# Reordered engine queues in the opening, the block steps and the last tile of a fused layer kernel

**Trace summary.** How to read it: one execution, slowest core, us unless ns; L and a number is a source line. 1 busy time by engine, 2 the same in 40 slices (tenths; PEclk the granted TensorE clock), 3 DMA queues, 4 the chain that set the end, 5 groups by cost and what they waited for, 6 DMA issues and landing times.

```text
span 586.5 us, 8477 instructions
## 1 busy us (share of the span) xinstructions
PE 561.8 (96%) x3270; PEld 490.0 (84%) x3270; DVE 392.9 (67%) x618; ACT 302.0 (51%) x512; POOL 81.5 (14%) x140
## 2 busy tenths in 40 slices
PE   2999999899999999999999999999999999999996
PEld 2898788788888888787865889999999999999995
DVE  6985999899789889734367886454564545645322
ACT  2978347747537743464676975443444434444100
POOL 5883041041012112222100000000000000000000
PEclk9999999999999999999999999999999999999999
DMA  8850025162442339588515698745543355433301
GB/s 313 309 178 36 37 85 164 52 201 73 144 143 73 108 115 304 173 266 282 188 55 125 164 251 189 162 144 133 155 137 109 111 140 168 122 107 82 99 36 73
DMA packets 51141, 85.17 MB, mean 145 GB/s; under 512 B 5163, under 2 KB 36267, under 8 KB 50974
## 3 DMA queue, kind: packets, MB, share of 16 engines
q1 hardware_dynamic: 50414, 80.44, 45.6%
q0 software_dynamic: 688, 4.19, 2.2%
HBM read 42.67 MB, written 31.47 MB: 126 GB/s over the span
## 4 chain that ended last, share of the span: by engine, by line
PE 73%; DVE 14%; ACT 5%; DMA 4%; issue 2%; SPq 1%; DVEq 0%; ACTq 0%
PE acc L1415 18%; PE acc L1417 17%; PE acc L1416 17%; PE side L1440 4%; PE tp L1415 3%; PE tp L1416 3%; PE tp L1417 3%; DMA taps<-kst 2%; PE tp L1392 2%; DMA m_nat<-in_L_attn_mask_dram 1%; PE side L1509 1%; DVE d_lo L1005 1%; DVE w_lo L1005 1%; PE side L1532 1%; DMA q_t<-d_t 1%
## 5 line engine op out<-in xcount | busy, mean ns | idle before, releaser
L1415 PE MATMUL acc<-w_hi,d_hi 128*128 128x512 f32 (+3 forms) x672 | 248.3, 370 | 4.0 <-DVE d_lo L1005 3.0
L1417 PE MATMUL acc<-w_hi,d_lo 128*128 128x512 f32 (+3 forms) x672 | 241.4, 359 | 0.0
L1416 PE MATMUL acc<-w_lo,d_hi 128*128 128x512 f32 (+3 forms) x672 | 240.8, 358 | 0.0
L1415 PEld LDWEIGHTS acc<-w_hi,d_hi 128*128 128x128 f32 x672 | 126.7, 189 | 22.5 <-issue 6.5
L1417 PEld LDWEIGHTS acc<-w_hi,d_lo 128*128 128x128 f32 x672 | 126.4, 188 | 18.9
L1416 PEld LDWEIGHTS acc<-w_lo,d_hi 128*128 128x128 f32 x672 | 126.7, 189 | 9.9
L774 ACT ACTIVATE kst<-side 128x512 f32<-128x512 f32 x32 | 18.9, 596 | 64.8 <-PE side L1440 57.1
L610 POOL TENSOR_TENSOR ltmp<-c_im,lead 128x1024 f32<-128x1024 f32 x12 | 29.9, 2488 | 156.1 <-DVE left L1134 156.1
L1028 DVE STREAM_TRANSPOSE dT<-q_t 128x1024 f32<-128x1024 f32 x20 | 46.0, 2302 | 3.5 <-DMA q_t<-d_t 3.0
L1417 PE MATMUL tp<-w_hi,d_lo 128*128 128x256 f32 x160 | 45.0, 281 | 0.0
L1415 PE MATMUL tp<-w_hi,d_hi 128*128 128x256 f32 x160 | 45.0, 281 | 0.0
(11 more groups left out here) (200 smaller groups left out, 850.2 us busy)
## 6 DMA issues: line engine op xcount, KB each, us to landing
q_t<-d_t SPq DMA_DIRECT2D x80, 128.0 KB, 3.4
out_dram<-h_t SPq DMA_DIRECT2D x19, 512.0 KB, 3.8
taps<-kst SPq DMA_DIRECT2D x16, 512.0 KB, 4.2
h_t<-taps SPq DMA_DIRECT2D x16, 512.0 KB, 3.3
mid_x<-h_t SPq DMA_DIRECT2D x16, 512.0 KB, 4.7
h_t<-mid_x SPq DMA_DIRECT2D x16, 512.0 KB, 5.2
m_nat<-in_L_attn_mask_dram SPq DMA_DIRECT2D x8, 512.0 KB, 7.4
w_nat<-in_L_attn_weight_dram SPq DMA_DIRECT2D x8, 512.0 KB, 5.4
```

What stands on the lines that cost most here:

```text
L1415: mm(dst, l_hi, r_hi, start=start, stop=False)
L1416: mm(dst, l_hi, r_lo, start=False, stop=False)
L1417: return mm(dst, l_lo, r_hi, start=False, stop=stop)
```

**Old kernel.**

| what | us |
|---|---|
| time, median of 3 runs (589.84 to 590.18) | 589.99 |
| the profiled execution's own time | 588.61 |
| its span in the trace | 586.5 |
| TensorE busy | 561.8 |
| VectorE busy | 392.9 |
| ScalarE busy | 302.0 |
| TensorE's first multiplication starts at | 8.22 |
| the first weight quarter starts at | 23.94 |
| GpSimd's last copy of `x` ends near | 48.5 |
| the first product of tile 2 starts at | 59.43 |

**Reference program.**

```python
h = K(log_dt, C=x, B, inv_A_real, A_imag, L=1024)   # 2 Re sum_n Cc exp(dtA l): (16, 128, 1024)
h = concatenate([h, txt], axis=1)                   # (16, 160, 1024), txt (16, 32, 1024)
w_masked = attn_w * repeat(block_sum(mask) > 0)     # blocks of 32x32 of a 1024x1024 weight
h = h + layernorm(h) @ w_masked.T
n = layernorm(h)                                    # seen as 8 batches of 320 rows
A_eff, B_eff = gate @ lora_A, gate @ lora_B         # one of 16 adapters for each batch, rank 32
h = h + n @ ffn_w + bias + (n @ A_eff.T) @ B_eff.T + (n @ A_sh.T) @ B_sh.T
```

**Patch.** Orders alone are changed. The text tile 0 is loaded ahead of the masks and handled first; transfers, ScalarE, VectorE and TensorE take the opening in another order, with some weight quarters cut in two. In steps with tables, and in step 14, the additions (`refine`) and the low part of the next tile come ahead of the factors or the sums. The low part of the shared adapter comes ahead of `refine`, with the statistics of a tile behind its high part. Two gating products go together at every second chunk. The last tile's lone columns are multiplied and added last.

```diff
-        UNITS = ["w0", "t0", "w1", "t1", ...
+        UNITS = ["t0", "w0", "w1", "t1", ...
# transfers
+            nat1(0)
             load_m(0)
+            load_m(1)
             load_w(0)
-            load_m(1)
             load_w(1)
+            load_m(2)
+            load_m(3)
+            nat1(1)
+            load_w(2)
+            load_w(3)
...
# ScalarE
+            hi_tile1(0)
             center(0)
             center(1)
             hi_weight(0)
-            hi_tile1(0)
...
                 if g == T1 - 4:
                     shared_hi()
+                    stats(g - 1)
...
-                if g < T1 - 2:
+                if g < T1 - 2 and g != T1 - 5:
                     stats(g)
# VectorE
             mask_weight(0)
+            mask_weight(1)
+            lo_tile1(0)
             mask_sums(2)
-            mask_weight(1)
             mask_sums(3)
             lo_weight(0)
             mask_weight(2)
-            lo_tile1(0)
+            lo_weight(1)
             mask_sums(4)
-            lo_weight(1)
             mask_weight(3)
...
                         tables(blocks[0] // QB)
-                        factors(blocks[0])
                         refine(g - 1)
                         lo_tile1(g + 1)
-                        sums(blocks[0])
+                        build(blocks[0])
...
                 elif g < T1 - 2:
+                    if g == T1 - 4:
+                        shared_lo()
                     refine(g - 1)
...
+                last = t == TILES - 1
+                if not last:
+                    lone()
                 dve.wait_ge(own, n_own[0])
                 V.tensor_tensor(h[:, own0:own0 + PAIR], side[...], h[:, own0:own0 + PAIR], ALU.add)
+                if last:
+                    dve.wait_ge(gemm_ok, t + 2)
+                    lone().then_inc(acc_free, 1)
# TensorE
+            tile_transposes(0)
             block_sums(0)
             block_sums(1)
             weight_tile(0)
-            tile_transposes(0)
             block_sums(2)
             weight_tile(1)
+            tile_transposes(1)
             block_sums(3)
-            tile_transposes(1)
+            quarter(0, 0, first)
+            block_sums(4)
             pe.wait_ge(m03_ok, 1)
             mode_transposes(0, 4)
-            block_sums(4)
             weight_tile(2)
-            quarter(0, 0)
+            quarter(0, 0, second)
...
-            quarter(1, 1)
             weight_tile(6)
-            quarter(0, 2)
+            quarter(1, 1, second)
+            quarter(1, 2)
             weight_tile(7)
-            quarter(1, 2)
-            quarter(0, 3).then_inc(gemm_ok, 1)
+            quarter(0, 2)
+            quarter(0, 3, first)
             pe.wait_ge(m45_ok, 1)
             mode_transposes(4, 2)
+            c_transposes(0)
+            quarter(0, 3, second).then_inc(gemm_ok, 1)
+            c_transposes(1)
+            c_transposes(2)
             tile_transposes(2)
-            for g in range(4):
-                c_transposes(g)
-            quarter(1, 3).then_inc(gemm_ok, 1)
+            c_transposes(3)
+            quarter(1, 3, first)
...
-                        b_gating(k)
+                        if k % 2:
+                            b_gating(k - 1)
+                            b_gating(k)
...
+                    up(g, (0, 1)).then_inc(gemm_ok, 1)
                     for n, k in enumerate(W2_ORDER):
                         product2(g, k, n, (2,))
-                    up(g).then_inc(gemm_ok, 1)
+                    up(g, (2,)).then_inc(gemm_ok, 1)
```

More of the change, by code:

```diff
@@ L254, in build_fusion_layer @@
         DIRECT = (0,)
-        UNITS = ["w0", "t0", "w1", "t1", "w2", "w3", "w4", "w5", "w6", "w7"] + [f"t{t}" for t in range(2, T1)]
+        UNITS = ["t0", "w0", "w1", "t1", "w2", "w3", "w4", "w5", "w6", "w7"] + [f"t{t}" for t in range(2, T1)]
         NALT = 10
@@ L377, in store_last @@
             def store_last(t):
-                own0 = PAIR * pair_of(t)
-                sp.wait_ge(rest_ok, t - T1 + 1)
-                sp.dma_start(out[t - T1 - NTXT, 0:H, 0:own0], h_t[BUF[t]][:, 0:own0]).then_inc(h_out[BUF[t]], 16)
+                sp.wait_ge(rest_ok, 1)
+                sp.dma_start(out[t - T1 - NTXT, 0:H, PAIR:D], h_t[BUF[t]][:, PAIR:D]).then_inc(h_out[BUF[t]], 16)
                 sp.wait_ge(acc_free, t + 1)
-                sp.dma_start(out[t - T1 - NTXT, 0:H, own0:D], h_t[BUF[t]][:, own0:D]).then_inc(h_out[BUF[t]], 16)
+                sp.dma_start(out[t - T1 - NTXT, 0:H, 0:PAIR], h_t[BUF[t]][:, 0:PAIR]).then_inc(h_out[BUF[t]], 16)
             def store_out(t):
@@ L396, in _ @@
             sp.dma_start(par[:, 1, N:XW], log_dt.rearrange("(h o) -> h o", o=1)).then_inc(par_in, 16)
+            nat1(0)
             load_m(0)
+            load_m(1)
             load_w(0)
-            load_m(1)
             load_w(1)
-            sp.dma_start(b_nat[:, :, :], B).then_inc(b_in, 16)
[L402 to L414, removed]
+            load_m(2)
[3 more added lines that the diff above has]
+            load_w(3)
+            load_m(4)
+            load_m(5)
+            load_w(4)
+            load_w(5)
+            load_m(6)
+            nat1(2)
+            sp.dma_start(x_nat[:, :, :, :], x.rearrange("c h n z -> h c n z")).then_inc(x_in, 16)
+            load_m(7)
+            sp.dma_start(b_nat[:, :, :], B).then_inc(b_in, 16)
+            load_w(6)
+            load_w(7)
             nat1(3)
@@ L789, in _ @@
             S.activation(par[:, 3, 0:N], par[:, 4, 0:N], ACT.Sin, scale=TWO_PI / 2).then_inc(sin1_ok, 1)
-            center(2)
             hi_weight(1)
@@ L793, in _ @@
             hi_tile1(1)
+            center(2)
+            spread(0)
             center(3)
-            spread(0)
             modes_out(0, 4, 0)
             hi_weight(2)
+            hi_weight(3)
+            center(4)
             mean(1)
-            center(4)
-            hi_weight(3)
+            hi_weight(4)
+            center(5)
             spread(1)
-            center(5)
-            hi_weight(4)
             center(6)
             hi_weight(5)
+            hi_weight(6)
             center(7)
@@ L808, in _ @@
             root(1)
-            hi_weight(6)
             hi_weight(7)
@@ L812, in _ @@
             modes_out(4, 2, 1)
+            waves(0, first=False)
             hi_tile1(2)
-            waves(0, first=False)
             def shared_hi():
@@ L1149, in _ @@
             mask_weight(2)
-            lo_tile1(0)
+            lo_weight(1)
             mask_sums(4)
-            lo_weight(1)
             mask_weight(3)
+            mask_sums(5)
             lo_tile1(1)
-            mask_sums(5)
             mask_weight(4)
             lo_weight(2)
+            mask_sums(6)
+            lo_weight(3)
+            mask_weight(5)
+            mask_sums(7)
+            mask_weight(6)
             dve.wait_ge(den_ok, 1)
             V.reciprocal(A(14), A(14)).then_inc(recip_ok, 1)
[L1160 to L1164, removed]
             lo_weight(4)
             mask_weight(7)
-            turns(0)
             lo_weight(5)
             lo_weight(6)
+            turns(0)
             lo_weight(7)
             newton(0)
-            for g in range(4):
-                c_out(g)
+            c_out(0)
+            newton(1)
+            c_out(1)
+            c_out(2)
             add_rows1(0)
-            newton(1)
+            c_out(3)
             lo_tile1(2)
-            for g in range(4, 8):
-                c_out(g)
+            c_out(4)
+            c_out(5)
             add_rows1(1)
+            c_out(6)
+            c_out(7)
             def split_fold(j):
@@ L1257, in _ @@
                     else:
-                        if blocks[0] % QB == 1:
+                        if blocks[0] % QB == 1 or g == 14:
                             refine(g - 1)
-                        build(blocks[0])
-                        if blocks[0] % QB != 1:
+                        factors(blocks[0])
+                        if g == 14:
+                            lo_tile1(g + 1)
+                        sums(blocks[0])
+                        if blocks[0] % QB != 1 and g != 14:
                             refine(g - 1)
@@ L1264, in _ @@
                             raw_turns(TURNS[g])
-                        lo_tile1(g + 1)
+                        if g != 14:
+                            lo_tile1(g + 1)
                         if g in TURNS:
@@ L1279, in _ @@
                 if g == T1 - 4:
-                    shared_lo()
                     lo_tile1(g + 1)
@@ L1323, in add_rows2 @@
                 V.tensor_tensor(h[:, two0:two0 + 2 * PAIR], acc[t % 2][:, HALF:D], h[:, two0:two0 + 2 * PAIR], ALU.add)
-                V.tensor_tensor(h[:, lone0:lone0 + PAIR], tp[t % 2][:, 0:PAIR], h[:, lone0:lone0 + PAIR], ALU.add)\
-                 .then_inc(rest_ok, 1)
+                lone = lambda: V.tensor_tensor(h[:, lone0:lone0 + PAIR], tp[t % 2][:, 0:PAIR], h[:, lone0:lone0 + PAIR], ALU.add)
+                last = t == TILES - 1
```

(69 more changed lines are left out.)

**Estimate beforehand.** TensorE, nearly saturated behind its first multiplications, was taken as the bound, so only its holes could be won: 4.6 + 2.0 + 1.2 + 1.3 = 9.1 us off 589.99, given back in part: 581.3 us, range 578.6 to 585.5.

**After the run.** Run time went down by 0.55%.

The kernel took 586.36 us (median of five runs, 586.02 to 587.39) against 589.99 us before: a ratio of 0.9945 with a 95% interval of 0.9932 to 0.9958, 3.6 us off. The forecast was 581.3 us, in a range of 578.6 to 585.5 us. The profiled execution took 586.27 us with a span of 584.1 us; the profiled execution before was itself 1.4 us under its median, so the two traces show 2.4 us of the 3.6.

A forecast was written before the change was run, and what follows sets the result against it.

The forecast's parts named there:

- the waits for low parts: Tile loop, steps with tables: TensorE's waits for `d_lo` should go, about 2.0 us of the 3.0.
- a block's factors: Tile loop: VectorE has no slack from 60 to 104 us, so some gain may return as a wait for these.
- The opening: Before the tile loop: tile 2's first product at 54.5 to 55 us instead of 59.4, 4.6 us.
- five operations less ahead of it: Opening, VectorE: second weight's low part, written at 20.70 us, has five things less ahead and is done near 19 us.
- The fear that VectorE's full queue would eat the lead: Loop, rival in the opening-alone run: VectorE, without slack from 60 to 104 us, returns the gain as waits: 589.5 to 590 us.
- Splitting the shared part first: Shared adapter's low part ahead of the additions: takes 1.2 of the 1.4 us TensorE waits for `bs_st`.
- The tail: Behind the last product: one add of 256 columns, 0.33 us, is left of VectorE's additions; 1.3 us.

**Why the prediction was wrong.**

The forecast was 581.3 us, 8.7 us off the old time; 3.6 us came. The main cause of the missing gain is the new order of step 9, the step with tables that works beside tile 9's product. The prediction said that with the additions and the next tile's low part ahead of the factors the waits for low parts would go and bring 2.0 us. In step 9 that order cost 4.1 us in the trace and 3.8 us when it alone was put into the old kernel (593.64 against 589.87 us). With step 9 alone put back, the changed kernel took 583.94 us instead of 586.36, which lies in the forecast's range (578.6 to 585.5 us), and its span fell from 584.1 to 580.0 us.

**The step that failed** is that an operation moved to the front of VectorE's queue will start there. The low part of tile 10 needs ScalarE's high part, and that needs transposes that stand in the middle of TensorE's product of tile 9, at 164.62 us. VectorE got there near 160.2 us and waited 5.70 us, with the ready factors behind in the same queue. In the old kernel the factors filled that time, and even so VectorE waited 1.16 us for this input: what was moved away was the cover of a wait. The row that tells it stood in the old timeline, here below the largest of TensorE's old waits for a low part:

```profile
117.22 0.50 PE L1415 MATMUL acc<-w_hi,d_hi 128*128 128x512 f32 x1 [1.56 <-DVE d_lo L1005]
...
168.23 1.29 DVE L1005 TENSOR_TENSOR d_lo<-tp,d_hi 128x512 fp32r<-128x512 f32 x2 [1.16 <-ACT d_hi L676]
```

Nor was there anything to win in step 9: TensorE's three old waits for a low part were for tiles 3, 6 and 15 (0.42, 1.56 and 0.99 us), none for tile 10 or 11. The prediction watched who waits on TensorE and feared for a block's factors; it did not ask when the moved operation's own input comes. In step 5 the same move cost little, since VectorE was so far behind that tile 6's high part was 0.40 us away; there a TensorE wait of 1.56 us for tile 6 became one of 2.23 us for tile 7, and about 0.5 us of the lead went. In step 12, the third with tables, the trace gained 0.4 us (from tile 13's transposes to tile 14's 15.38 us instead of 15.81).

**The price of a wait** was left out too: the forecast counted waits by their length alone. Behind the 2.23 us wait TensorE ran at a granted clock of 0.50, 1.2 GHz, from 185.8 to 189.2 us, which cost another 1.6 us. The Trainium skill, in "TensorE: Matmul & The Clock Gate", Part 1, says that the gate's trace events show half and full rate only; the traces here agree, with 0.50 and 1.00. The same part of the Trainium skill says that the number of matmuls that run slow at a kernel's start varies from run to run. The traces here show something like it in the middle of a kernel: of two equal waits only one is followed by the slow clock, and not the same one in each kernel.

**The opening** was right in mechanism and mis-sized: 4.6 us were forecast for the first product of tile 2, 2.5 us came (59.43 to 56.94). The low part of the second weight starts at 18.43 instead of 20.70 us, 2.3 us earlier; the forecast counted five operations less ahead of it, but by the diff it is one, a mask sum, beside the hole that tile 0 now fills. The first quarter starts 4.2 us earlier, but partly because it now comes ahead of the third weight's transposes: at equal work, by the last weight's transposes, the lead was 2.7 us. Then tile 2's high part, moved behind the waves on ScalarE, held VectorE for 1.52 us and TensorE for 1.19 us; the forecast doesn't name that move. With it put back ahead, the product started at 55.41 us, 4.0 us ahead of the old kernel, though the time (585.56 against 586.36 us) doesn't prove a gain. The fear that VectorE's full queue would eat the lead didn't come true: the old kernel with the new opening alone took 586.03 us, 3.8 us under 589.87, and kept its lead through the loop.

**Other terms.** In step 14 the low part ahead of the sums did what was hoped: the 0.99 us wait went, and the trace gained 1.3 us from tile 14 to tile 16 (not run alone). Splitting the shared part first won 0.7 us of the 1.2 forecast, as another input now comes last. About 0.5 us was lost at the passage to the second product, where TensorE's wait for the second weight's low part (`w_lo`) grew from 0.28 to 1.52 us. It is 0.32 us with the opening alone, so a part of the change behind the opening does it; which one (gating in pairs, or the shared split with its statistics) wasn't tried.

**The tail** gave 2.0 us (a lead of 0.4 before it, 2.4 at the end) where 1.3 were forecast. The additions gave just those 1.3 us: one of 0.42 us is left behind the last product, and the last store is issued 0.48 us after TensorE's last matmul instead of 1.78. The other 0.7 us weren't counted: the last store took about 2.25 us from issue to the end of the span instead of 2.97. It is no longer issued 0.37 us behind a larger one; that this is the reason is likely (2.3 us in both other traces with the new tail, 2.9 in both with the old), but no run varied it alone. In the traces the sum is 2.5 - 2.1 + 2.0 = 2.4 us: opening, loop and passage, tail. A tail alone wasn't run.

**What to carry to other kernels.**

Before an operation is moved ahead in an engine's in-order queue, look up when its own input is ready; if the old trace shows even a short wait for that input at the old place, the work in front of it was free cover, and moving the operation ahead turns that work into delay for all that follows. The same kind of reordering can help in one step of a loop (14, by 1.3 us), do little in another (5) and cost 4 us in a third (9), so judge each step by its own rows. Price a TensorE wait of about 2 us with the slow clock that may follow it, not by its length alone.

**What the runs showed of the hardware.**

A TensorE wait of 2.2 us is followed by a half-rate clock in some places and executions and not in others: in the changed kernel the wait that ended at 185.58 us was (0.50 from 186 to 188 us), the equal one that ended at 128.70 us was not (1.00 from 129 to 131 us), and with tile 2's high part put back it was the first that slowed and the second that didn't. With step 9 put back, runs at a mean granted clock of 1.000 took 582.20 and 583.48 us and runs at 0.997 took 584.40 and 585.02 us, a spread as large as many changes of order are worth. The mean clock doesn't order runs everywhere: of the old kernel's runs the one at 1.000 took 589.73 us, those at 0.997 and 0.998 took 589.50 to 590.69 us, and one at 0.991 took 591.38 us.

The granted clock doesn't show every slow stretch either. At 12.18 us in the old kernel eight 128x128 transposes take 1.97 us and at 27.04 us 1.07 us, and the granted clock reads 1.00 in both places. Why the early ones are slow isn't shown.
